# Finished rows worked on behind single units, bad sets counted later, blocks counted 294 wide, in a two-pass graph kernel

**Profile.** The page is one execution under the profiler, slowest core; times in us unless marked ns, Lnnn a source line. Parts: engine busy times, 40 slices in busy tenths (PEclk is TensorE's granted clock), DMA queues, the critical chain, the costliest instruction groups (busy, mean ns, idle before and its releaser), DMA issues.

```text
span 3245.8 us, 104802 instructions
## 1 busy us (share of the span) xinstructions
PE 2681.4 (83%) x36959; PEld 2269.1 (70%) x36960; DVE 2174.9 (67%) x7090; ACT 1654.8 (51%) x3593; POOL 2065.5 (64%) x2040
## 2 busy tenths in 40 slices
PE   4889888989988889895888888888888888825767
PEld 4777777778877778784677777777777777614444
DVE  5788888887888888863466666666656666525544
ACT  1455555555555545551455655665656656523444
POOL 6776666666666666664776665665656657347640
PEclk7899999998999999996799999999999999956778
DMA  7421111111111111114222222222222222159995
GB/s 136 63 51 51 46 45 49 46 46 47 45 46 49 46 47 49 48 46 125 53 71 63 59 60 61 65 62 60 59 63 62 62 65 60 46 70 95 142 154 192
DMA packets 201665, 219.59 MB, mean 68 GB/s; under 512 B 103896, under 2 KB 155186, under 8 KB 201234
## 3 DMA queue, kind: packets, MB, share of 16 engines
q0 software_dynamic: 68224, 146.21, 22.6%
q1 hardware_dynamic: 133010, 67.11, 7.5%
HBM read 168.30 MB, written 44.87 MB: 66 GB/s over the span
## 4 chain that ended last, share of the span: by engine, by line
PE 46%; DVE 17%; issue 14%; POOL 9%; ACT 6%; DVEq 5%; DMA 3%; SPq 0%; POOLq 0%; ACTq 0%
PE py L723 15%; PE win L735 7%; POOL arena L620 6%; PE win L702 6%; PE py L735 6%; DVE stages L1330 5%; PE pt L764 4%; ACT arena L1023 3%; DVE arena L1308 3%; POOL gnat L620 3%; PE pm L712 2%; DVE temps L1372 2%; DMA gnat<-gm_scratch,cidx 2%; PE py L702 1%; DVEq L1330 1%
## 5 line engine op out<-in xcount | busy, mean ns | idle before, releaser
L620 POOL DMA_INDIRECT arena<-in_L_rec_E,idx_ring x916 | 995.9, 1087 | 457.0 <-issue 263.3
L620 POOL DMA_INDIRECT arena<-h_scratch,idx_ring x916 | 876.6, 957 | 474.8 <-issue 303.3
L1330 DVE TENSOR_SCALAR stages<-arena,stages 128x128 f32<-128x128 f32 x2700 | 771.0, 362 | 421.6 <-PE win L735 241.2
L723 PE MATMUL py<-gnat,arena 128*32 128x128 f32 x21600 | 774.7, 283 | 87.3 <-ACT arena L1023 68.3
L723 PEld LDWEIGHTS py<-gnat,arena 128*32 128x32 f32 x21600 | 562.5, 112 | 193.0 <-ACT arena L1023 131.3
L1010 ACT ACTIVATE arena<-pm,stages 128x512 f16<-128x512 f32 (+1 forms) x756 | 484.3, 641 | 318.9 <-PE pm L712 285.2
L735 PE MATMUL win<-stages 128*128 128x128 f32 x3600 | 557.7, 298 | 61.8 <-DVE stages L1330 61.8
L1308 DVE TENSOR_SCALAR arena<-arena 128x128 f32<-128x128 f32 x1840 | 498.6, 356 | 135.6 <-issue 70.6
L735 PEld LDWEIGHTS win<-stages 128*128 128x128 f32 x3600 | 459.7, 199 | 170.0 <-DVE stages L1330 99.0
L1017 ACT COPY stages<-py 128x512 f32<-128x512 f32 (+1 forms) x756 | 407.7, 539 | 319.9 <-PE py L723 248.3
L1023 ACT ACTIVATE arena<-arena,stages 128x512 f32<-128x512 f16 (+1 forms) x756 | 512.9, 678 | 1.0 <-issue 0.9
(11 more groups left out here) (213 smaller groups left out, 2298.6 us busy)
## 6 DMA issues: line engine op xcount, KB each, us to landing
scores<-stages SPq DMA_DIRECT2D x24, 768.0 KB, 21.6
arena<-in_L_rec_E,idx_ring POOLq DMA_INDIRECT x916
arena<-h_scratch,idx_ring POOLq DMA_INDIRECT x916
gm_scratch<-temps SPq DMA_DIRECT2D x48, 256.0 KB, 2.4
h_scratch<-temps SPq DMA_DIRECT2D x24, 256.0 KB
small<-in_L_rec_E SPq DMA_DIRECT2D x24, 256.0 KB
scores<-arena SPq DMA_DIRECT2D x8, 768.0 KB, 3.3
arena<-gm_scratch,cidx POOLq DMA_INDIRECT x100, 15.5
```

The lines of the kernel that those rows point to most:

```text
L620: nc.gpsimd.indirect_dma_start(dst, None, src, bass.IndirectOffsetOnAxis(ap=index, axis=0)).then_inc(s, 16)
L723: last = mm(brow_ps[at, c * D:(c + 1) * D], oh[:, c * P + j * TILE:c * P + (j + 1) * TILE], gnat_b[:, min(b % CH * LANES + j, BLK - 1), :] ...
L1330: v.tensor_scalar(bsel[:, u % 2, c, :], iota, brow[:, at], bval[:, at], ALU.is_equal, ALU.mult).then_inc(bsel_ready, 1)
```

**Old kernel.**

| | us |
|---|---|
| median of three runs | 3249.11 (3247.16 to 3253.48) |
| the profiled execution | 3247.54 |
| its span | 3245.8 |
| TensorE matmul busy | 2681.4 (83%) |
| VectorE busy | 2174.9 (67%) |
| ScalarE busy | 1654.8 (51%) |
| GpSimd busy | 2065.5 (64%) |

**Computes.**

```python
h = E; acc = E                                   # E: 12500 x 128
for _ in range(2):                               # two passes over 200,000 edges
    h = _l2norm(segment_sum(adj_val[:, None] * h[adj_col], adj_row, 12500))
    acc = acc + h
graph_item_embs = acc / 3
hidden = graph_item_embs[items]                  # 1024 sessions x 50 items
seq_hidden = take_along_axis(hidden, alias_inputs[..., None], axis=1)
mask = (inputs != 0)[..., None]
hs = sum(seq_hidden * mask, 1) / sum(mask, 1)
nh = tanh(concatenate([flip(pos_emb), seq_hidden], -1) @ w1)
nh = sigmoid(nh @ glu1_w.T + glu1_b + (hs @ glu2_w.T)[:, None, :])
sess = sum(nh @ w2 * mask * seq_hidden, 1)
scores = 12 * _l2norm(sess) @ _l2norm(graph_item_embs).T   # 1024 x 12500
```

**Change tried.** Quad steps move from the end of a direct group to places behind chosen units, on TensorE, ScalarE and VectorE. The copy of the product rows (`mrow`) moves from the last step of a quad to `unit_rows`. In the second pass the copy of a quad's columns no longer waits for the quad before it to be done, but for its products (`q_m`), and TensorE waits for `q_mrow` before it writes that bank again. The single matmul that counts bad sets goes from unit 9 to unit 15 of a period, behind the pieces of the same unit. The counts per block are made by 12 matmuls of 294 columns in place of 36 of 98.

```diff
--- before.py
+++ after.py
@@ -419,9 +419,9 @@
         def sort_at(n, step):
             return n * S_ALL + step
 
-        SORT = {"columns": 0, "hot": (1, 2, 3), "order": 4, "pairs": 4, "codes": 5, "ranks": (6, 7, 8), "slots": 9,
+        SORT = {"columns": 0, "hot": (1, 2, 3), "order": 4, "pairs": 4, "codes": 5, "ranks": (6, 7, 8), "slots": 9, "bad": 15,
                 "ninths": {10: (0, 1), 11: (2,), 12: (3, 4), 13: (5,), 14: (6, 7), 15: (8,)}, "decode": 17, "place": 18}
-        SORT_ALONE = {"columns": 0, "hot": (0, 0, 0), "order": 0, "pairs": 0, "codes": 0, "ranks": (1, 1, 1), "slots": 1,
+        SORT_ALONE = {"columns": 0, "hot": (0, 0, 0), "order": 0, "pairs": 0, "codes": 0, "ranks": (1, 1, 1), "slots": 1, "bad": 4,
                       "ninths": {2: (0, 1, 2), 3: (3, 4, 5), 4: (6, 7, 8)}, "decode": 4, "place": 5}
 
         steppers = {}
@@ -568,7 +568,7 @@
                     sp.dma_start(erow[0:LASTB, 1, :], E[FB * P:N, :]).then_inc(loaded["Erow"], 16)
                 sp.wait_ge(n_add, q + 2)
                 sp.dma_start(rows_of(gm_dram, q, n)[:, :, 0:D], hrow[:, 0:n, :]).then_inc(g_stored, 16)
-                sp.wait_ge(q_mrow, q + 1)
+                sp.wait_ge(q_mrow, q + 2)
                 sp.dma_start(rows_of(gm_dram, q, n)[:, :, D:2 * D], mrow[:, 0:n, :]).then_inc(m_stored, 16)
 
             quads_of(sp, "sp")
@@ -750,13 +750,10 @@
             def sort_sums(n, m, when):
                 if when["order"] == m:
                     pe.wait_ge(sort_step, sort_at(n, S_HOT))
-                    for a in range(PART):
-                        for r in range(BQ):
-                            last = mm(order_ps[:, a, :], before, block_hot[:, a * BQ + r, :], start=r == 0, stop=r == BQ - 1)
+                    hot = block_hot.rearrange("p (a r) b -> p r a b", r=BQ)
+                    for r in range(BQ):
+                        last = mm(order_ps, before, hot[:, r, :, :], start=r == 0, stop=r == BQ - 1)
                     last.then_inc(order_done, 1)
-                if when["slots"] == m:
-                    pe.wait_ge(sort_step, sort_at(n, S_RANK))
-                    mm(bad_ps, every, bad16, start=True, stop=True).then_inc(bad_done, 1)
                 for e in when["ninths"].get(m, ()):
                     a, part = e * PIECE // BQ, e * PIECE % BQ
                     pe.wait_ge(sort_step, sort_at(n, S_RANK + 2 * (e + 1)))
@@ -764,6 +761,9 @@
                         last = mm(slots_ps[:, a, :, :], slot_hot[:, e % 2, c, :], recs[:, e % 2, c, :, :],
                                   start=part + c == 0, stop=part + c == BQ - 1)
                     last.then_inc(ninth_done, 1)
+                if when["bad"] == m:
+                    pe.wait_ge(sort_step, sort_at(n, S_RANK))
+                    mm(bad_ps, every, bad16, start=True, stop=True).then_inc(bad_done, 1)
                 if when["decode"] == m:
                     pe.wait_ge(sort_step, sort_at(n, S_PLACE))
                     tr(place_ps, place_f, ident[:, :]).then_inc(place_done, 1)
@@ -803,6 +803,8 @@
                     slow_group(NG - 1, Q)
 
             def item_rows(q, n, layer):
+                if layer:
+                    pe.wait_ge(q_mrow, q + 1)
                 pe.wait_ge(n_cp, q + (layer * QUADS + 1))
                 for b in range(n):
                     last = tr(pt[0][:, b * P:(b + 1) * P], quadT[:, b * P:(b + 1) * P], ident[:, :])
@@ -843,7 +845,19 @@
                 pe.wait_ge(wt_sb, 1)
                 mm(py[0][:, 3 * P:3 * P + L], w1_sb[:, 0, :], posT[:, :], start=True, stop=True).then_inc(wt_ps, 1)
 
-            QUAD_SLOTS = {"rows": (1, 4), "total": (2, 5), "products": (2, 5), "unit": (3, 5)}
+            QUAD_UNITS = {"rows": (3, 12), "total": (6, 15), "products": (8, 17), "unit": (10, 19)}
+
+            def quad_steps(ready, layer, i, u):
+                for x in range(2):
+                    if QUAD_UNITS["rows"][x] == u:
+                        quad_step(pe, ready, i, (first_rows, second_rows)[layer], layer == 0)
+                    if layer:
+                        if QUAD_UNITS["total"][x] == u:
+                            quad_step(pe, ready, i, total_columns, False)
+                        if QUAD_UNITS["products"][x] == u:
+                            quad_step(pe, ready, i, total_products, False)
+                        if QUAD_UNITS["unit"][x] == u:
+                            quad_step(pe, ready, i, unit_columns, True)
 
             def alone(layer):
                 for m in range(ALONE):
@@ -869,17 +883,8 @@
                         unit(layer, i, u, first, final)
                         if layer == 0 and not final:
                             sort_sums(i + 1, u, SORT)
-                    if not first:
-                        for x in range(2):
-                            if QUAD_SLOTS["rows"][x] == m:
-                                quad_step(pe, ready, i, (first_rows, second_rows)[layer], layer == 0)
-                            if layer:
-                                if QUAD_SLOTS["total"][x] == m:
-                                    quad_step(pe, ready, i, total_columns, False)
-                                if QUAD_SLOTS["products"][x] == m:
-                                    quad_step(pe, ready, i, total_products, False)
-                                if QUAD_SLOTS["unit"][x] == m:
-                                    quad_step(pe, ready, i, unit_columns, True)
+                        if not first:
+                            quad_steps(ready, layer, i, u)
 
             pe.wait_ge(first_ready, 1)
             mm(first_bc, ones[:, :], first_f, start=True, stop=True).then_inc(first_ps, 1)
@@ -1048,7 +1053,11 @@
                     act.wait_ge(acc_complete, layer + 1)
                 else:
                     act.wait_ge(acc_done, add_place(layer, i, LAST_PART) + 1)
-                act.wait_ge(quad_done, v + 1)
+                if layer:
+                    act.wait_ge(quad_done, QUADS + 1)
+                    act.wait_ge(q_m, q + 1)
+                else:
+                    act.wait_ge(quad_done, v + 1)
                 nc.scalar.copy(quadT[:, 0:n * P], accT[:, bass.ds(q * QR, n * P)]).then_inc(n_cp, 1)
 
             def first_columns(q, i, n):
@@ -1074,7 +1083,16 @@
                 act.wait_ge(n_add, q + 2)
                 norms(lambda b: hrow[:, b, :], lambda b: grow[:, b, :], 1, n, q_ss, q + 1, q_root)
 
-            QUAD_SLOTS = {"columns": (0, 3), "norms": (1, 4), "total": (2, 5)}
+            QUAD_UNITS = {"columns": (2, 11), "norms": (4, 13), "total": (7, 16)}
+
+            def quad_steps(ready, layer, i, u):
+                for x in range(2):
+                    if QUAD_UNITS["columns"][x] == u:
+                        quad_step(act, ready, i, (first_columns, second_columns)[layer], False)
+                    if QUAD_UNITS["norms"][x] == u:
+                        quad_step(act, ready, i, (first_norms, second_norms)[layer], layer == 0)
+                    if layer and QUAD_UNITS["total"][x] == u:
+                        quad_step(act, ready, i, total_norms, True)
 
             def alone(layer):
                 for j in range(SETS):
@@ -1102,14 +1120,8 @@
                         columns(TAIL_SET, direct_use(layer, i, ahead), REST_COL)
                     for u in units_of(m):
                         unit(layer, i, u, final)
-                    if not first:
-                        for x in range(2):
-                            if QUAD_SLOTS["columns"][x] == m:
-                                quad_step(act, ready, i, (first_columns, second_columns)[layer], False)
-                            if QUAD_SLOTS["norms"][x] == m:
-                                quad_step(act, ready, i, (first_norms, second_norms)[layer], layer == 0)
-                            if layer and QUAD_SLOTS["total"][x] == m:
-                                quad_step(act, ready, i, total_norms, True)
+                        if not first:
+                            quad_steps(ready, layer, i, u)
 
             quads_of(act, "act")
             nc.scalar.preload_act_table_set("sqrt_and_others")
@@ -1202,7 +1214,8 @@
             for j in range(SETS):
                 dve.sem_inc(summed[j], 1)
             dve.sem_inc(acc_done, SETS)
-            for s in (sl_group, quad_done, seq_free[0], seq_free[1], dist_done, oh_ready, brow_ready, bsummed, n_add):
+            for s in (sl_group, quad_done, seq_free[0], seq_free[1], dist_done, oh_ready, brow_ready, bsummed, n_add,
+                      q_m, q_mrow):
                 dve.sem_inc(s, 1)
             for s in (h_stored, g_stored, m_stored):
                 dve.sem_inc(s, 16)
@@ -1531,10 +1544,11 @@
                 v.scalar_tensor_tensor(grow[:, 0:n, :], hrow[:, 0:n, :], 1.0, over(rn[:, 1, 0:n], n), ALU.mult, ALU.mult
                                        ).then_inc(q_g, 1)
 
-            def split_units(q, i, n):
-                dve.wait_ge(q_m, q + 1)
+                dve.wait_ge(q_m, q + 2)
```

(23 more changed lines are left out.)

**After the run.** New time over old: 1.0089, so slower.

| | before | after |
|---|---|---|
| median of five runs, us | 3249.11 (3247.16 to 3253.48) | 3281.27 (3270.87 to 3284.65) |
| span of the profiled execution, us | 3245.8 | 3282.9 |
| last transpose of the first pass's sort (L769) starts at, us | 1407.7 | 1519.1 |
| from there to the end, us | 1838.1 | 1763.8 |

The change made the kernel slower: the ratio over all the runs is 1.0089, with a 95% interval of 1.0066 to 1.0112 (that of the two medians alone is 1.0099). The two passes went opposite ways. The first got 111.4 us longer (1519.1 - 1407.7), and everything behind it 74.3 us shorter (1838.1 - 1763.8).

A forecast was written before the change was run, and what follows sets the result against it. TensorE was taken to bound both passes, VectorE close behind while sorting. Gains of 0 to 9, 0 to 5 and 43 us against about 25 us lost summed to about -21 us: 3,228 us, range 3,188 to 3,262.

The forecast's parts named there:

- The way to the other side: Both passes: ScalarE's mid-unit steps cost 75 us, only 40 us of waits go, ending at 3,280 us; chance of slower 0.23.
- Nothing, or 5 us at most: First pass, wider block counts: one 1.79 us run shortens by 0.3 us where VectorE is later; gain nothing or 5 us.
- Count of bad sets later: First pass: most of TensorE's 3.2 us wait for the flags reappears at the sorted pieces; 0 to 9 us gained.
- Steps behind single units in the second pass: Second pass: half of 47 us of TensorE waits per 600 us goes, 43 us gained over 1,090 us.
- ScalarE's steps no longer hidden: One or both passes: ScalarE's 1.5 to 2 us steps lose cover of sixteen matmuls; about 25 us lost over 25 quads.
- VectorE's step ahead of the ranks: First pass: the finished rows' 2 us of VectorE work now comes before the ranks; no separate cost given.

**Why the prediction was wrong.**

**The outcome.** I forecast 3,228 us (3,188 to 3,262) and a faster kernel; it took 3281.27 us and was 0.9% slower. The main cause is where TensorE's loops came to lie in instruction memory. The wide counts per block (12 matmuls of 294 columns for 36 of 98) took 48 instructions out of the first pass's loop and 96 ahead of it, and with that TensorE sat 3.3 us at every branch back in the first pass (0.3 us before) and about 3.8 us in the second (1.3 us before). With the narrow counts put back alone the changed kernel took 3145.41 us, 0.9717 of the kernel before; with the wide counts kept and only TensorE's two loops moved to other slots (a slot is an instruction's place, counted round by 256) it took 3140.97 us. The kernel before, with nothing altered but the slots of TensorE's and VectorE's loops, went from 3238.54 to 3374.57 us. The wide counts cost about 3.7% (1.0089 - 0.9717), nearly all of it by moving code. The later count of bad sets cost another 1.8% (0.9717 - 0.9535), and the moved steps, with narrow counts and the early count, win 4.7% (1 - 0.9535), which did not make up for both.

The way to the other side that I named, ScalarE's steps costing 75 us, ended at 3,280 us, next to the 3281.27 us measured. That is luck: TensorE's waits for ScalarE's one-hots in the first pass were 24.0 us after the change and 23.8 us before, and moving code alone took the loss away.

**"Nothing, or 5 us at most" gained by the wide counts.** This step failed and decided the sign. I priced the matmuls (0.3 us a period estimated, 0.13 us measured) and not the change of the program's length. The profile before had the sign of it in the waits on issue: 10.5 us in 8 times at L702 in the second pass, up to 1.4 us each. I took them for the cost of steps sitting in a row and counted them as time to be won. They stand at the first group of a period, the loop's edge: with TensorE's loops placed in the changed kernel the row fell from 42.2 to 0.6 us (1700 to 2700 us). The wait is not the whole price either. From 1750 to 2650 us a matmul took 64.3 ns of busy time in the changed kernel and 62.2 ns with the narrow counts back, the granted clock being 0.96 and 1.00; over 13,586 matmuls that is about 29 us of slower matmuls beside 42 us of idle time.

**Count of bad sets later: "0 to 9 us" gained.** I had it right that the wait would reappear at the sorted pieces, and wrong that this is neutral. On the kernel with narrow counts, putting the count back early took 59 us off (3145.41 to 3085.94 us). In the period looked at, one joined wait of 4.65 us stood right before the stretch that TensorE paces, and the clock granted there was 0.50 for 13.7 us (3.66 us for sixteen matmuls against 1.89 us). With the count early the wait was 3.36 us, the clock was at 0.50 for 6.8 us, and the slow matmuls ran while VectorE was still the later engine, so that TensorE did not wait at the pieces at all. From 300 to 1300 us the mean granted clock was 0.94 in place of 0.92, and the same 12,864 matmuls came with about 26 us less busy time and 11 us less idle time. I had quoted such a slow group after a wait (3.54 us) and did not ask which stretch would now receive it.

**Steps behind single units in the second pass: "43 us" gained.** The mechanism was right and the size far too small. With the narrow counts and the early count of bad sets put back, which keeps the moved steps and the finer guards (the copy of a quad's columns waits for the products of the quad before, not for its end), the kernel took 3085.94 us, 0.9535 of the kernel before; the part behind the first pass took 1677.5 us where it took 1838.1 us, 161 us less. Not half but all of the waits for selections left the list, and the granted clock from 1750 to 2650 us rose from 0.97 to 1.00. In those 900 us TensorE did 13,607 matmuls in place of 12,047, at 62.1 ns of busy time each (844.65 / 13,607) in place of 65.0 (783.31 / 12,047). Over the 12,047 of before that is about 36 us less busy and 68 us less idle time. I counted idle time only, and only half of it.

**ScalarE's steps no longer hidden: "25 us" lost.** Not borne out at that size. TensorE's wait for ScalarE's one-hots in the second pass, 1700 to 2700 us, went from 29.4 to 40.7 us, on 13% more work; net of that, some 7 us. In the first pass it stayed at 23.7 us (23.8 before).

**VectorE's step ahead of the ranks.** I named it only in passing. Putting it back behind units 9 and 20 alone made the kernel with narrow counts slower, 3174.54 against 3145.41 us, because the idle time gathered into one wait of up to 7.6 us at the pieces. That was tried with the late count of bad sets only.

**What stays open.** That the wait at the edge is a fetch of code is inferred: it follows the loops' place alone, and the packets of instructions in queue q8 are 347 and 349 in the two kernels that have it, 335 in the six others. Which slots of the closing branch are safe was not mapped; of those that I set, 45 and 17 cost 3.8 and 4.3 us at most, while 189 and 200 (the placed kernels) cost 0.3 us or less at a period's first group. Whether the wide counts cost anything besides moving code is not settled: with TensorE's loops placed the first pass ended 14 us later with wide counts than with narrow ones (1470.6 against 1456.9 us), while the kernels' times are the same (3140.97 and 3145.41 us). How the 161 us divide between the steps' places and the finer guards was not tried.

**What to carry to other kernels.**

A loop body as long as this one has a price at its branch back that depends on where the code lies, so any edit that adds or drops instructions on the critical engine can move the time by per cents: read the wait on issue of the first instruction of an iteration before and after, and place the loop heads before judging an edit. A wait on an engine whose clock falls is not neutral to move: here one joined wait was worse than a shorter one taken earlier, and a wait was cheapest where another engine still set the pace behind it. Moving steps of a side job from group boundaries to places behind single units, with finer guards, took away more than their listed waits, because the clock stayed up as well.

**What the runs showed of the hardware that I had not expected.**

- The same kernel took 3238.54 or 3374.57 us, 4.1% apart, by the slots of its loops alone.
- VectorE's waits at its loop edge fell from 3.7 to 1.0 us a period with its loops placed (51.4 us in 14 times to 13.9 in 14), and the instruction packets in q14 from 172 to 53, with no gain in time (3140.97 and 3144.38 us). On an engine that does not set the pace there, this was free.
- Where a count of 0.18 us stands decided 59 us (3145.41 against 3085.94 us), 3.3 us for each of 18 periods, although the wait is only 1.3 us longer with the count late (4.65 against 3.36 us). The rest is matmuls at about half the speed (3.66 against 1.89 us for sixteen): in the two periods looked at, the granted clock was 0.50 for 13.7 us around the longer wait and for 6.8 us around the shorter.
